# Compact low and high halves of q and v in a per-token attention kernel, placed on a block diagonal by ScalarE

## The chip, the cores and the metric

The kernel runs on one core of a Trainium2 chip. Its time is the device time of one execution in microseconds (us); lower is better. The page and the views of the trace come from one profiled execution. TensorE (PE in the rows; PEld is its weight load), VectorE (DVE), ScalarE (ACT), GpSimd (POOL) and SyncE (SP) each run an instruction queue of their own and meet at semaphores.

## What is computed

64 sequences of 96 tokens with 1024 features are built. 64 of the 96 tokens come from a state-space kernel (sums of complex powers), 32 from an embedding table. Then one block with a kind of attention and one with experts follow:

```python
h = concatenate([ssm_tokens, embedded_text], axis=1)
h = h + attn(layernorm(h)); h = h + ffn(layernorm(h))
# attn: q, k, v have 32 heads of 32 features for each token
scores = einsum("bshd,bstd->bsht", q, k) / sqrt(32)   # heads against heads of the same token
context = einsum("bsht,bstd->bshd", softmax(scores), v)
# ffn: x @ W_base.T + the two best of 8 LoRA experts of rank 8
```

So the attention is among the 32 heads of one token: for each token a 32x32 matrix of scores, and no token sees another.

## The kernel before

The 6144 rows are done in 48 steps j of 128 tokens, three (s = 0, 1, 2) in each pass of a loop with 16 passes; the first and the last pass are written out. Rows of step s=0 come from the text, the others from the state-space part, for which GpSimd makes two small matrices (`sv_gen`, lines 261 to 287) and TensorE 16 matmuls (`tokgen`, line 867).

The large matmuls are in f16 with operands split in a high and a low half: x = hi + lo. Each product is three passes (hi hi, hi lo, lo hi; line 860). A high half is a ScalarE copy to f16; a low half is a VectorE subtraction of the high one from the f32 values. `unit` (line 878) is one half of one 1024x1024 projection: 8 chunks x 3 passes = 24 matmuls with 512 columns. `project` (line 887) does units 0 to 5 of the next step: q (0, 1), k (2, 3) and v (4, 5). They alternate between two PSUM tiles `pj`, so unit u waits (line 895) until VectorE has evacuated unit u-2 with a transpose in blocks of 32 (`evac`, line 500) into `qT` or `kvT`, in which partition 32g + d holds feature d of one token of group g. `kvT` holds k first and v afterwards. `add_bias` (line 505) scales and adds the bias.

Scores (line 924) and context (line 941) use `diag`, a block-diagonal matrix of 128x128 for each of 32 groups of four tokens: the 32 columns of each token's q (or v) lie in its own quadrant, the rest is zero. ScalarE writes the high half of `diag` in four copies, one for each quadrant of 32 partitions (`diag_hi`, line 789), and VectorE the low half in four subtractions (`diag_lo`, line 512), each 32x1024. `diag` serves q for the scores and v for the context, in turn.

The order on each engine is written out by hand. In a step j:

- TensorE: scores of j; `tokgen` where s is 0 or 2; units 0 to 3 of j+1; context of j; unit 4 and three chunks of unit 5; transposes of `xn2` (line 875); the rest of unit 5; transposes of `xn1` for j+2; the router (line 959); 45 of 48 matmuls of the base weight; the transpose of `hs` (line 975); the rest and the experts (line 980).
- VectorE (`step`, line 636): softmax (lines 647 to 655), v's low quadrants 0 and 1, evacuation 0, v's low quadrants 2 and 3, the transpose of the probabilities `pT` (line 662) after GpSimd's product with 1/sum (line 336), their low half `p_lo` (line 664), evacuation 1, bias of q, statistics of a later step, evacuations 2 and 3, bias of k, transpose of the context (line 676), residual sum (679), statistics (480, 484), low half of k (684), `xn2` (line 488, after GpSimd's rstd of line 296), evacuation 4, `xn1`, low half of x2 (493), q's four low quadrants, evacuation 5, bias of v, low half of x1, and then some 16 small instructions of the router that end with `hs` (line 736).
- ScalarE (`step`, line 819): exponential (824), v's high quadrants, `h_evac` (778), high half of the probabilities (831), of k (834), of x2 (784), q's high quadrants, high half of x1, the router's exponential, `hsT`.

Before step 0 ScalarE computes sums of squares of each weight (`sum_squares`, line 760), from which GpSimd (`root_max`, line 244) and VectorE (`scale_weight`, line 550, for the fourth in line 619) find a scale, and both split the weights.

Of the kernel before, what the change touches and what calls it, by code (L numbers as in the profile page):

```python
# [15 lines left out]
F32 = mybir.dt.float32  # L16
F16 = mybir.dt.float16
I32 = mybir.dt.int32
U32 = mybir.dt.uint32
ALU = mybir.AluOpType  # L20
ACT = mybir.ActivationFunctionType
AX = mybir.AxisListType

P = 128
D = 1024
KC = D // P
NHEAD = 32
HD = D // NHEAD
G = P // 32
# [30 lines left out]
def build_kernel(nc, craw, phase, abslog, consts, ids, table, wq, wk, wv, wb, bias, gate_a, lora_b, out):  # L60
    with ExitStack() as ctx:
        def sb(name, shape, dt):
            return ctx.enter_context(nc.sbuf_tensor(name, shape, dt))
# [12 lines left out]
        biasT = sb("biasT", [P, 3, 32], F32)  # L76
        idx_all = sb("idx_all", [P, NIT], U32)
        idx_now = sb("idx_now", [P, 1], U32)
        ssq = sb("ssq", [P, 4, KC], F32)
        root = sb("root", [P, 4, KC], F32)  # L80
# [13 lines left out]
        smax = sb("smax", [P, 32], F32)  # L94
        ssum = sb("ssum", [P, 32], F32)
        srec = sb("srec", [P, 32], F32)
        moe = sb("moe", [P, 96], F32)
        midx = sb("midx", [P, 8], U32)
        hsf = sb("hsf", [P, NL], F32)
        hs2 = sb("hs2", [P, 2, NL], F16)  # L100
# [6 lines left out]
        def view(words):  # L107
            at[0] += words
            return area[:, at[0] - words:at[0]]
# [14 lines left out]
        diag = diag_words.bitcast(F16).rearrange("p (s t m) -> p s t m", s=2, m=P)  # L124
# [9 lines left out]
        qT = view(D)  # L134
        kvT = view(D)

# [36 lines left out]
        proj evac biased k_hi k_lo dq_hi dq_lo dv_hi dv_lo  # L173
# [186 lines left out]
        def _(dve):  # L360
# [129 lines left out]
            def split_lo(n, xT, hi_sem, lo_sem):  # L490

                dve.wait_ge(S[hi_sem], n + 1)
                v.tensor_tensor(xT[:, 1, :, :].rearrange("p k t -> p (k t)"), ps_t[:, :],  # L493
                                xT[:, 0, :, :].rearrange("p k t -> p (k t)"), ALU.subtract).then_inc(S[lo_sem], 1)

            def evac(n, u):

                dst = (qT, kvT, kvT)[u // 2].rearrange("p (t b) -> p b t", b=32)[:, 16 * (u % 2):16 * (u % 2) + 16, :]
                dve.wait_ge(S["proj"], 6 * n + u + 1)
                v.transpose(dst, pj[u % 2][:, :].rearrange("p (b t) -> p b t", t=32)).then_inc(S["evac"], 1)  # L500

            def add_bias(n, w):
                t3 = (qT, kvT, kvT)[w].rearrange("p (t b) -> p t b", b=32)
                dve.wait_ge(S["evac"], 6 * n + 2 * w + 2)
                v.scalar_tensor_tensor(t3, t3, QKV_DOWN, biasT[:, w, :][:, None, :].broadcast_to([P, 32, 32]),  # L505
                                       ALU.mult, ALU.add).then_inc(S["biased"], 1)

            def diag_lo(src, hi_sem, lo_sem, n, quadrants=range(G)):
                for r in quadrants:
                    q = slice(32 * r, 32 * r + 32)  # L510
                    dve.wait_ge(S[hi_sem], G * n + r + 1)
                    ins = v.tensor_tensor(diag[q, 1, :, q], src[q, :].rearrange("p (t b) -> p t b", b=32),  # L512
                                          diag[q, 0, :, q], ALU.subtract)
                if r == G - 1:
                    ins.then_inc(S[lo_sem], 1)
# [90 lines left out]
            dve.wait_ge(S["diag0"], 1)  # L606
            diag_lo(qT, "dq_hi", "dq_lo", 0)
# [10 lines left out]
            split_lo(1, x1T, "x1_hi", "x1_lo")  # L618
            scale_weight("b")
# [16 lines left out]
            def step(i, s, last):  # L636
# [20 lines left out]
                diag_lo(kvT, "dv_hi", "dv_lo", j, (0, 1))  # L657
                if more:
                    evac(j + 1, 0)
                diag_lo(kvT, "dv_hi", "dv_lo", j, (2, 3))  # L660
# [9 lines left out]
                if more:  # L670
                    for u in (2, 3):
                        evac(j + 1, u)
                    add_bias(j + 1, 1)

# [20 lines left out]
                if more:  # L695
                    diag_lo(qT, "dq_hi", "dq_lo", j + 1)
                    evac(j + 1, 5)
                    add_bias(j + 1, 2)
                if make:
                    split_lo(j + 2, x1T, "x1_hi", "x1_lo")  # L700

# [47 lines left out]
        def _(act):  # L749
# [23 lines left out]
            def h_evac(q, slot, j):  # L773

                act.wait_ge(S["tokgen_ps"], q + 1)
                if not (isinstance(j, int) and j == 0):
                    act.wait_ge(S["row_out"], 16 * j)
                a.activation(h_buf[slot], ps_t[:, :], ACT.Copy).then_inc(S["h_tok"], 1)
# [7 lines left out]
            def diag_hi(src, done):  # L786
                for r in range(G):
                    q = slice(32 * r, 32 * r + 32)
                    a.activation(diag[q, 0, :, q], src[q, :].rearrange("p (t b) -> p t b", b=32), ACT.Copy)\  # L789
                        .then_inc(S[done], 1)  # L790

# [17 lines left out]
            act.wait_ge(S["diag0"], 1)  # L809
            act.wait_ge(S["biased"], 1)  # L810
            diag_hi(qT, "dq_hi")
            act.wait_ge(S["biased"], 2)
            a.activation(kT2[:, 0, :], kvT, ACT.Copy).then_inc(S["k_hi"], 1)
            h_evac(0, 1, 0)
            sum_squares("b")
            hi_of(1, x1T, "x1t_ps", "x1_hi", 6)
            weight_hi("b")

            def step(i, s, last):
                j = 3 * i + s  # L820
                more = not (last and s == 2)
                make = s == 0 or not last
                act.wait_ge(S["ssub"], j + 1)
                a.activation(prob, prob, ACT.Exp, scale=fac[:, 3:4]).then_inc(S["sexp"], 1)  # L824
                act.wait_ge(S["scores"], j + 1)
                act.wait_ge(S["biased"], 3 * j + 3)
                diag_hi(kvT, "dv_hi")
                if make and s != 1:
                    h_evac(2 * i + 1 + s // 2, (s + 2) % 3, j)
                act.wait_ge(S["pT_d"], j + 1)  # L830
                a.activation(pT2[:, 0, :], pT, ACT.Copy).then_inc(S["p_hi"], 1)  # L831
                if more:
                    act.wait_ge(S["biased"], 3 * j + 5)
                    a.activation(kT2[:, 0, :], kvT, ACT.Copy).then_inc(S["k_hi"], 1)  # L834
                hi_of(j, x2T, "x2t_ps", "x2_hi")
                if more:
                    act.wait_ge(S["ctx_ps"], j + 1)
                    act.wait_ge(S["biased"], 3 * j + 4)
                    diag_hi(qT, "dq_hi")
                if make:  # L840
                    hi_of(j + 2, x1T, "x1t_ps", "x1_hi", 6 * j + 12)
                act.wait_ge(S["lg"], j + 1)
                a.activation(moe[:, 8:16], moe[:, 0:8], ACT.Exp, bias=moe[:, 48:49], accum_out=moe[:, 49:50])\
                    .then_inc(S["gexp"], 1)
                act.wait_ge(S["hst_ps"], j + 1)
                a.activation(hsT[:, :], ps_hs, ACT.Copy).then_inc(S["hst_sb"], 1)
# [11 lines left out]
        def _(pe):  # L858
# [52 lines left out]
            def step(i, s, last):  # L911
# [5 lines left out]
                pe.wait_ge(S["dq_lo"], j + 1)  # L917
# [17 lines left out]
                pe.wait_ge(S["dv_lo"], j + 1)  # L935
# [106 lines left out]
```

## Time and profile before

| | |
|---|---|
| Median of 3 runs | 2820.21 us (2819.73, 2820.21, 2824.07) |
| Span of the profiled execution | 2823.4 us, 50067 instructions |
| Own time of the profiled execution | not listed apart; of the three times only 2824.07 us is above its span |
| TensorE, its mean granted clock | busy 2538.1 us (90%), 0.974 |
| VectorE | busy 2233.1 us (79%), 2820 instructions |
| ScalarE | busy 798.2 us (28%), 903 instructions |
| GpSimd | busy 612.6 us (22%) |

A row of a timeline has the start, the duration, engine and line, the operation, its output and input tiles with shape and type, how many instructions are merged, and in brackets the idle time of the engine before it with what ended that. The name `area` stands for one large SBUF tensor that holds `diag`, `qT`, `kvT`, `xn`, the halves of x1, x2, k and of the probabilities, and the weights. The ends of matmuls are modelled, so neighbouring ones overlap by a little.

### The profile page before, as it was taken

Reading aid. Unit: us, or ns where it says so; the run is one execution under the profiler, and the core shown is the slowest. Engines: PE = TensorE matmul, PEld = TensorE weight load, DVE = VectorE, ACT = ScalarE, POOL = GpSimd, SP = SyncE. Lnnn points to the kernel's source line nnn. Section 1 sums busy time; section 2 is a strip of 40 time slices with the busy share of each in tenths; the row PEclk is TensorE's granted clock in tenths of the full one; section 3 lists DMA queues with packets and bytes.
Section 4 is the critical chain, followed back from the end, with each engine's and each line's share of the span. In section 5 each row is a group of like instructions: output and inputs, shape, how many; then the busy total and the mean of one; then the engine's idle time right before and its main releaser. Section 6 shows DMA issues by size and latency. Waiting matters only on the chain.

```text
span 2823.4 us, 50067 instructions
## 1 busy us (share of the span) xinstructions
PE 2538.1 (90%) x21104; PEld 1333.3 (47%) x21104; DVE 2233.1 (79%) x2820; ACT 798.2 (28%) x903; POOL 612.6 (22%) x485
## 2 busy tenths in 40 slices
PE   1469999999999999999999999999999999999995
PEld 0135545445544545454454545554454554445553
DVE  6878888787878878787887778878777887878775
ACT  4632323222222222232323222222223232222321
POOL 3331312222122222212222131222213122221200
PEclk9789999999999999999999999999999999999997
DMA  4200000000000000000000000000000000000000
GB/s 200 99 4 19 19 19 11 19 19 9 19 19 19 11 9 26 12 19 19 19 11 9 26 11 19 11 19 19 9 27 11 19 11 19 19 9 19 16 9 16
DMA packets 20933, 63.42 MB, mean 22 GB/s; under 512 B 2817, under 2 KB 11137, under 8 KB 19585
## 3 DMA queue, kind: packets, MB, share of 16 engines
q1 hardware_dynamic: 18432, 51.89, 4.9%
q0 software_dynamic: 2304, 8.39, 0.9%
q8 instruction: 187, 3.06, 0.4%
q14 instruction: 10, 0.07, 0.0%
HBM read 32.75 MB, written 27.53 MB: 21 GB/s over the span
## 4 chain that ended last, share of the span: by engine, by line
DVE 42%; PE 36%; issue 14%; ACT 7%; POOL 1%; DVEq 0%; DMA 0%; POOLq 0%; ACTq 0%
PE pj L881 23%; DVE area L512 17%; DVE area L500 5%; PE ps_s L924 4%; PE ps_c L941 4%; DVE area L493 2%; DVE area L662 2%; DVE area L649 2%; DVE smax L647 2%; DVE ssum L651 2%; ACT area L824 2%; PE ps_t L875 2%; ACT area L784 2%; ACT area L831 2%; PE pj L980 1%
## 5 line engine op out<-in xcount | busy, mean ns | idle before, releaser
L881 PE MATMUL pj<-area 128*128 128x512 f16 x9216 | 2051.6, 381 | 122.7 <-DVE area L500 91.7
L881 PEld LDWEIGHTS pj<-area 128*128 128x128 f16 x9216 | 886.0, 98 | 1194.4 <-DVE area L500 110.1
L512 DVE TENSOR_TENSOR area<-area 32x1024 f16<-32x1024 f32 x384 | 592.9, 1544 | 4.7
L336 POOL TENSOR_TENSOR area<-area,srec 128x1024 f32<-128x1024 f32 x48 | 135.3, 2819 | 1324.5 <-DVE srec L655 1324.5
L789 ACT ACTIVATE area<-area 32x1024 f16<-32x1024 f32 x384 | 403.1, 1050 | 7.0
L500 DVE STREAM_TRANSPOSE area<-pj 128x512 f32<-128x512 f32 x288 | 307.0, 1067 | 86.0 <-PE pj L881 83.6
L293 POOL TENSOR_SCALAR rs<-mv 128x1 f32<-128x1 f32 x96 | 53.5, 557 | 742.1 <-DVE mv L484 742.0
L784 ACT ACTIVATE area<-ps_t 128x1024 f16<-128x1024 f32 x96 | 98.2, 1023 | 348.4 <-PE ps_t L875 347.3
L834 ACT ACTIVATE area<-area 128x1024 f16<-128x1024 f32 x47 | 49.7, 1057 | 499.3 <-DVE area L505 499.3
L505 DVE SCALAR_TENSOR_TENSOR area<-area,biasT 128x1024 f32<-128x1024 f32 x144 | 177.1, 1230 | 5.2
L924 PE MATMUL ps_s<-area 128*128 128x32 f16 x4608 | 124.0, 178 | 37.7 <-issue 37.7
L875 PE MATMUL ps_t<-const_sb,area 128*128 128x128 f32 x768 | 103.2, 278 | 55.7 <-DVE area L488 55.7
L824 ACT ACTIVATE area<-area,fac 128x1024 f32<-128x1024 f32 x48 | 55.1, 1148 | 333.7 <-DVE area L649 333.7
L924 PEld LDWEIGHTS ps_s<-area 128*128 128x128 f16 x4608 | 122.7, 97 | 51.8 <-issue 43.7
L647 DVE TENSOR_REDUCE smax<-ps_s 128x32 f32<-128x1024 f32 x48 | 58.8, 1224 | 107.6 <-PE ps_s L924 107.6
L831 ACT ACTIVATE area<-area 128x1024 f16<-128x1024 f32 x48 | 50.7, 1057 | 328.4 <-DVE area L662 328.4
L941 PE MATMUL ps_c<-area 128*128 128x32 f16 x4608 | 122.8, 176 | 15.7 <-issue 15.7
L941 PEld LDWEIGHTS ps_c<-area 128*128 128x128 f16 x4608 | 122.4, 96 | 26.9 <-issue 15.8
L875 PEld LDWEIGHTS ps_t<-const_sb,area 128*128 128x128 f32 x768 | 87.4, 142 | 85.7 <-issue 64.2
L664 DVE TENSOR_TENSOR area<-area 128x1024 f16<-128x1024 f32 x48 | 84.3, 1756 | 53.9 <-ACT area L831 53.9
L493 DVE TENSOR_TENSOR area<-ps_t,area 128x1024 f16<-128x1024 f32 x96 | 117.2, 1221 | 12.0 <-ACT area L784 7.1
L634 DVE SCALAR_TENSOR_TENSOR area<-pj,fac,area 128x512 f32<-128x512 f32 x96 | 67.7, 747 | 73.0 <-PE pj L980 73.0
(147 smaller groups left out, 1795.4 us busy)
## 6 DMA issues: line engine op xcount, KB each, us to landing
out_rows<-area SPq DMA_DIRECT2D x48, 512.0 KB, 2.7
area<-in_wq SPq DMA_DIRECT2D x2, 2048.0 KB, 12.6
area<-in_wk SPq DMA_DIRECT2D x2, 2048.0 KB, 21.9
area<-in_wv SPq DMA_DIRECT2D x2, 2048.0 KB, 30.9
area<-in_craw SPq DMA_DIRECT2D x32, 128.0 KB, 2.1
area<-in_wb SPq DMA_DIRECT2D x2, 2048.0 KB, 10.2
power_tables<-area SPq DMA_DIRECT2D x1, 2304.0 KB, 6.9
area<-power_tables SPq DMA_DIRECT2D x32, 72.0 KB, 2.0
```

The lines of the kernel that those rows point to most:

```text
L336: g.tensor_tensor(out=p3, in0=p3, in1=srec[:, :, None].broadcast_to([P, 32, 32]), op=ALU.mult)\
L493: v.tensor_tensor(xT[:, 1, :, :].rearrange("p k t -> p (k t)"), ps_t[:, :], xT[:, 0, :, :].rearrange("p k t -> p (k t)"), ALU.subtract).th ...
L500: v.transpose(dst, pj[u % 2][:, :].rearrange("p (b t) -> p b t", t=32)).then_inc(S["evac"], 1)
L505: v.scalar_tensor_tensor(t3, t3, QKV_DOWN, biasT[:, w, :][:, None, :].broadcast_to([P, 32, 32]), ALU.mult, ALU.add).then_inc(S["biased"], 1)
L512: ins = v.tensor_tensor(diag[q, 1, :, q], src[q, :].rearrange("p (t b) -> p t b", b=32), diag[q, 0, :, q], ALU.subtract)
L647: v.tensor_reduce(smax[:, :], sc3, AX.X, ALU.max).then_inc(S["smax_d"], 1)
L784: a.activation(xT[:, 0, :, :].rearrange("p k t -> p (k t)"), ps_t[:, :], ACT.Copy).then_inc(S[done], 1)
L789: a.activation(diag[q, 0, :, q], src[q, :].rearrange("p (t b) -> p t b", b=32), ACT.Copy)\
L875: ins = t.transpose(ps_t[:, P * k:P * (k + 1)], xn[:, P * k:P * (k + 1)], ident)
L881: ins = t.matmul(dst, xT[:, x, k, :], w[:, k, y, HALF * half:HALF * (half + 1)], start=(k == 0 and a == 0), stop=(stop and k == KC - 1 and ...
L924: ins = t.matmul(ps_s[:, 32 * tt:32 * tt + 32], diag[:, x, tt, :], kT2[:, y, 32 * tt:32 * tt + 32], start=((x, y) == (0, 0)), stop=((x, y) ...
L941: ins = t.matmul(ps_c[:, 32 * tt:32 * tt + 32], diag[:, x, tt, :], pT2[:, y, 32 * tt:32 * tt + 32], start=((x, y) == (0, 0)), stop=((x, y) ...
```

## The change

A new tile `d_hi` (128x1024, f16) holds the high half of q, later of v, in compact form, written by one ScalarE copy. One VectorE subtraction over all 128 partitions writes the low half in compact form over the first half of the words of `qT` or `kvT`. ScalarE then copies both by quadrants into `diag`: 16 quadrant copies in a step, where there were 8. VectorE's 8 quadrant subtractions are gone. As v's low half now lies in `kvT`, VectorE waits for its copies before evacuation 2. Some small tiles share memory (`ssum` and `srec` with `smax`; `ssq` and `root` with `hsf`) and `moe` is shorter.

```diff
@@ tiles
+        d_hi = sb("d_hi", [P, D], F16)
+        q_lo, v_lo = (x.bitcast(F16)[:, 0:D] for x in (qT, kvT))
@@ VectorE helpers
-            def diag_lo(src, hi_sem, lo_sem, n, quadrants=range(G)):
...
+            def low_q(n):
+                dve.wait_ge(S["q_hi"], n + 1)
+                v.tensor_tensor(q_lo, qT, d_hi[:, :], ALU.subtract).then_inc(S["q_lo"], 1)
+            def low_v(n):
+                dve.wait_ge(S["v_hi"], n + 1)
+                v.tensor_tensor(v_lo, kvT, d_hi[:, :], ALU.subtract).then_inc(S["v_lo"], 1)
@@ VectorE, before the steps
-            dve.wait_ge(S["diag0"], 1)
-            diag_lo(qT, "dq_hi", "dq_lo", 0)
+            low_q(0)
...
             split_lo(1, x1T, "x1_hi", "x1_lo")
+            low_v(0)
             scale_weight("b")
@@ VectorE, step
-                diag_lo(kvT, "dv_hi", "dv_lo", j, (0, 1))
                 if more:
                     evac(j + 1, 0)
-                diag_lo(kvT, "dv_hi", "dv_lo", j, (2, 3))
...
                 if more:
+                    dve.wait_ge(S["dv_lo"], G * (j + 1))
                     for u in (2, 3):
                         evac(j + 1, u)
                     add_bias(j + 1, 1)
+                    low_q(j + 1)
...
                 if more:
-                    diag_lo(qT, "dq_hi", "dq_lo", j + 1)
                     evac(j + 1, 5)
                     add_bias(j + 1, 2)
                 if make:
                     split_lo(j + 2, x1T, "x1_hi", "x1_lo")
+                if more:
+                    low_v(j + 1)
@@ ScalarE helpers
+            def high_q(n):
+                act.wait_ge(S["biased"], 3 * n + 1)
+                a.activation(d_hi[:, :], qT, ACT.Copy).then_inc(S["q_hi"], 1)
+            def high_v(n):
+                act.wait_ge(S["biased"], 3 * n + 3)
+                a.activation(d_hi[:, :], kvT, ACT.Copy).then_inc(S["v_hi"], 1)
+            def place(part, src, done, quadrants):
+                for r in quadrants:
                     q = slice(32 * r, 32 * r + 32)
+                    a.activation(diag[q, part, :, q], src[q, :].rearrange("p (t b) -> p t b", b=32), ACT.Copy)\
                         .then_inc(S[done], 1)
+            # place_q_hi, place_q_lo, place_v_hi, place_v_lo: a wait for the compact half, then place
...
@@ ScalarE, before the steps
-            act.wait_ge(S["diag0"], 1)
-            act.wait_ge(S["biased"], 1)
-            diag_hi(qT, "dq_hi")
+            high_q(0)
             act.wait_ge(S["biased"], 2)
             a.activation(kT2[:, 0, :], kvT, ACT.Copy).then_inc(S["k_hi"], 1)
+            act.wait_ge(S["diag0"], 1)
+            place_q_hi(0)
             h_evac(0, 1, 0)
+            place_q_lo(0, range(G))
             sum_squares("b")
             hi_of(1, x1T, "x1t_ps", "x1_hi", 6)
+            high_v(0)
             weight_hi("b")
@@ ScalarE, step
+                place_v_hi(j, (0, 1))
                 act.wait_ge(S["ssub"], j + 1)
                 a.activation(prob, prob, ACT.Exp, scale=fac[:, 3:4]).then_inc(S["sexp"], 1)
-                act.wait_ge(S["scores"], j + 1)
-                act.wait_ge(S["biased"], 3 * j + 3)
-                diag_hi(kvT, "dv_hi")
+                place_v_hi(j, (2, 3))
                 if make and s != 1:
                     h_evac(2 * i + 1 + s // 2, (s + 2) % 3, j)
+                place_v_lo(j, (0,))
                 act.wait_ge(S["pT_d"], j + 1)
                 a.activation(pT2[:, 0, :], pT, ACT.Copy).then_inc(S["p_hi"], 1)
-                if more:
+                place_v_lo(j, (1, 2, 3))
+                if more:
+                    high_q(j + 1)
                     act.wait_ge(S["biased"], 3 * j + 5)
                     a.activation(kT2[:, 0, :], kvT, ACT.Copy).then_inc(S["k_hi"], 1)
+                if more:
+                    act.wait_ge(S["ctx_ps"], j + 1)
+                    place_q_hi(j + 1)
+                    place_q_lo(j + 1, (0, 1))
                 hi_of(j, x2T, "x2t_ps", "x2_hi")
                 if more:
-                    act.wait_ge(S["ctx_ps"], j + 1)
-                    act.wait_ge(S["biased"], 3 * j + 4)
-                    diag_hi(qT, "dq_hi")
+                    place_q_lo(j + 1, (2, 3))
                 if make:
                     hi_of(j + 2, x1T, "x1t_ps", "x1_hi", 6 * j + 12)
+                if more:
+                    high_v(j + 1)
@@ TensorE, step: ahead of the scores (and likewise, with dv_hi and dv_lo, ahead of the context)
-                pe.wait_ge(S["dq_lo"], j + 1)
+                pe.wait_ge(S["dq_hi"], G * (j + 1))
+                pe.wait_ge(S["dq_lo"], G * (j + 1))
```

## Rows read from the trace of the kernel before

**Rows 1.** The page, part 1: busy time, share of the span, instructions.

```profile
PE 2538.1 (90%) x21104; PEld 1333.3 (47%) x21104; DVE 2233.1 (79%) x2820; ACT 798.2 (28%) x903; POOL 612.6 (22%) x485
```

**Rows 2.** The page, part 5, whole run; then waits, 400 to 2700 us.

```profile
L881 PE MATMUL pj<-area 128*128 128x512 f16 x9216 | 2051.6, 381 | 122.7 <-DVE area L500 91.7
...
PE pj L881 <- DVE area L500: 66.0, 55, 1.8
...
PE ps_s L975 <- DVE hs L736: 21.9, 41, 0.5
```

**Rows 3.** Timeline of TensorE, 1400 to 1620 us.

```profile
1413.26 5.35 PE L881 MATMUL pj<-area 128*128 128x512 f16 x24 [1.70 <-DVE area L500]
...
1445.85 2.56 PE L924 MATMUL ps_s<-area 128*128 128x32 f16 x96
...
1451.13 15.71 PE L881 MATMUL pj<-area 128*128 128x512 f16 x72
1468.61 5.35 PE L881 MATMUL pj<-area 128*128 128x512 f16 x24 [1.77 <-DVE area L500]
...
1476.20 7.28 PE L881 MATMUL pj<-area 128*128 128x512 f16 x33
1483.48 1.06 PE L875 MATMUL ps_t<-const_sb,area 128*128 128x128 f32 x8
...
1499.68 0.23 PE L975 MATMUL ps_s<-ident,hs 128*128 128x128 f16 x1 [0.53 <-DVE hs L736]
...
1527.23 5.35 PE L881 MATMUL pj<-area 128*128 128x512 f16 x24 [1.18 <-DVE area L500]
```

**Rows 4.** Timeline of VectorE, a step s=2, 1446 to 1500 us.

```profile
1453.88 4.06 DVE L512 TENSOR_TENSOR area<-area 32x1024 f16<-32x1024 f32 x2
...
1465.53 2.08 DVE L664 TENSOR_TENSOR area<-area 128x1024 f16<-128x1024 f32 x1 [1.12 <-ACT area L831]
...
1475.12 1.22 DVE L505 SCALAR_TENSOR_TENSOR area<-area,biasT 128x1024 f32<-128x1024 f32 x1
1476.39 1.25 DVE L676 STREAM_TRANSPOSE area<-ps_c 128x1024 f32<-128x1024 f32 x1
...
1482.52 0.81 DVE L488 TENSOR_SCALAR area<-area,mv,rs 128x1024 f32<-128x1024 f32 x1 [0.80 <-POOL rs L296]
...
1486.78 4.89 DVE L512 TENSOR_TENSOR area<-area 32x1024 f16<-32x1024 f32 x4
```

**Rows 5.** Single lines, whole run: duration in ns, least, median, greatest.

```profile
L789 ACT ACTIVATE area<-area x384: 1038/1052/1057, 128.3 to 2783.6; 32x1024 f16<-32x1024 f32 x192
...
L684 DVE TENSOR_TENSOR area<-area x47: 1169/1170/1173, 206.9 to 2754.7; 128x1024 f16<-128x1024 f32 x47
...
L664 DVE TENSOR_TENSOR area<-area x48: 1224/2073/2080, 190.2 to 2791.1; 128x1024 f16<-128x1024 f32 x48
```

**Rows 6.** Timeline of ScalarE, the same step s=2.

```profile
1484.58 1.02 ACT L784 ACTIVATE area<-ps_t 128x1024 f16<-128x1024 f32 x1 [7.15 <-PE ps_t L875]
```

**Rows 7.** Timeline of GpSimd, the same step, and the product of the last step.

```profile
1465.26 1.26 POOL L287 TENSOR_TENSOR area<-area 128x512 f32<-128x512 f32 x1
...
1480.83 0.94 POOL L293 TENSOR_SCALAR rs<-mv 128x1 f32<-128x1 f32 x1 [8.34 <-DVE mv L484]
...
2782.39 2.81 POOL L336 TENSOR_TENSOR area<-area,srec 128x1024 f32<-128x1024 f32 x1 [25.86 <-DVE srec L655]
```

**Rows 8.** Stretch of step 0: busy us of each engine, PEclk, DMA share, GB/s.

```profile
183.70:186.00 2.30, 2.30 (x6) 0.85 (x7) 2.29 (x2) 0.00 (x0) 2.22 (x2) 0.53 0.00 0
```

**Rows 9.** Timelines of ScalarE and TensorE, start and step 0.

```profile
134.80 1.02 ACT L760 ACTIVATE ps_c<-area 128x1024 f32<-128x1024 f32 x1
...
183.68 7.04 PE L881 MATMUL pj<-area 128*128 128x512 f16 x24 [3.05 <-DVE area L500]
193.22 7.04 PE L881 MATMUL pj<-area 128*128 128x512 f16 x24 [2.51 <-DVE area L500]
```

**Rows 10.** Timeline of VectorE, last step.

```profile
2782.22 6.52 DVE L512 TENSOR_TENSOR area<-area 32x1024 f16<-32x1024 f32 x4
```

More of the change, by code:

```diff
@@ L76, in build_kernel @@
         biasT = sb("biasT", [P, 3, 32], F32)
+        d_hi = sb("d_hi", [P, D], F16)
         idx_all = sb("idx_all", [P, NIT], U32)
         idx_now = sb("idx_now", [P, 1], U32)
-        ssq = sb("ssq", [P, 4, KC], F32)
-        root = sb("root", [P, 4, KC], F32)
         amax = sb("amax", [P, 6], F32)
@@ L94, in build_kernel @@
         smax = sb("smax", [P, 32], F32)
-        ssum = sb("ssum", [P, 32], F32)
-        srec = sb("srec", [P, 32], F32)
-        moe = sb("moe", [P, 96], F32)
+        ssum = smax
+        srec = ssum
+        moe = sb("moe", [P, 58], F32)
         midx = sb("midx", [P, 8], U32)
         hsf = sb("hsf", [P, NL], F32)
+        ssq, root = (hsf[:, 32 * i:32 * i + 32].rearrange("p (n k) -> p n k", n=4) for i in range(2))
         hs2 = sb("hs2", [P, 2, NL], F16)
@@ L172, in build_kernel @@
         sv_done tokgen_ps h_tok stat1 rstd1 xn1 x1t_ps x1_hi x1_lo
-        proj evac biased k_hi k_lo dq_hi dq_lo dv_hi dv_lo
+        proj evac biased k_hi k_lo q_hi q_lo v_hi v_lo dq_hi dq_lo dv_hi dv_lo
         scores smax_d ssub sexp ssum_d srec_d pnorm pT_d p_hi p_lo
@@ L496, in evac @@
             def evac(n, u):
+                dve.wait_ge(S["proj"], 6 * n + u + 1)
                 dst = (qT, kvT, kvT)[u // 2].rearrange("p (t b) -> p b t", b=32)[:, 16 * (u % 2):16 * (u % 2) + 16, :]
-                dve.wait_ge(S["proj"], 6 * n + u + 1)
                 v.transpose(dst, pj[u % 2][:, :].rearrange("p (b t) -> p b t", t=32)).then_inc(S["evac"], 1)
             def add_bias(n, w):
+                dve.wait_ge(S["evac"], 6 * n + 2 * w + 2)
                 t3 = (qT, kvT, kvT)[w].rearrange("p (t b) -> p t b", b=32)
-                dve.wait_ge(S["evac"], 6 * n + 2 * w + 2)
                 v.scalar_tensor_tensor(t3, t3, QKV_DOWN, biasT[:, w, :][:, None, :].broadcast_to([P, 32, 32]),
                                        ALU.mult, ALU.add).then_inc(S["biased"], 1)
-            def diag_lo(src, hi_sem, lo_sem, n, quadrants=range(G)):
[L509 to L515, printed above, removed]
+            def low_q(n):
[4 more added lines that the diff above has]
+                v.tensor_tensor(v_lo, kvT, d_hi[:, :], ALU.subtract).then_inc(S["v_lo"], 1)
             def first_norm(n, slot, kind, q):
@@ L784, in hi_of, with place_q_hi, place_q_lo, place_v_hi @@
                 a.activation(xT[:, 0, :, :].rearrange("p k t -> p (k t)"), ps_t[:, :], ACT.Copy).then_inc(S[done], 1)
-            def diag_hi(src, done):
-                for r in range(G):
+            def high_q(n):
[6 more added lines that the diff above has]
+                for r in quadrants:
                     q = slice(32 * r, 32 * r + 32)
-                    a.activation(diag[q, 0, :, q], src[q, :].rearrange("p (t b) -> p t b", b=32), ACT.Copy)\
+                    a.activation(diag[q, part, :, q], src[q, :].rearrange("p (t b) -> p t b", b=32), ACT.Copy)\
                         .then_inc(S[done], 1)
+            def place_q_hi(n):
+                act.wait_ge(S["q_hi"], n + 1)
+                place(0, d_hi, "dq_hi", range(G))
+            def place_q_lo(n, quadrants):
+                act.wait_ge(S["q_lo"], n + 1)
+                place(1, q_lo, "dq_lo", quadrants)
+            def place_v_hi(n, quadrants):
+                act.wait_ge(S["scores"], n + 1)
+                act.wait_ge(S["v_hi"], n + 1)
+                place(0, d_hi, "dv_hi", quadrants)
+            def place_v_lo(n, quadrants):
+                act.wait_ge(S["v_lo"], n + 1)
+                place(1, v_lo, "dv_lo", quadrants)
             sum_squares("q")
@@ L933, in step @@
                         project(j + 1, u, None if first else 2 * j - 1)
-                pe.wait_ge(S["dv_lo"], j + 1)
+                pe.wait_ge(S["dv_hi"], G * (j + 1))
+                pe.wait_ge(S["dv_lo"], G * (j + 1))
                 pe.wait_ge(S["p_lo"], j + 1)
```

## The prediction

> **What bounds the kernel now.** I read the page's busy shares first. TensorE is busy for 90% of the span and VectorE for 79%, and ScalarE for 28% [rows 1]. The kernel is therefore near its TensorE work, and a faster VectorE pays only where TensorE stands idle for it. So I read next what TensorE waits for. Over the whole run, its large matmuls (line 881) waited 91.7 us for the evacuations of line 500. In the stretch from 400 to 2700 us, which holds 41 steps, that was 66.0 us, or 1.61 us a step, and the transpose of line 975 waited 21.9 us, or 0.53 us a step, for `hs` [rows 2]. These two are all that can be won in a steady step; other gaps of TensorE are not VectorE's.
>
> The TensorE timeline shows where they are [rows 3]. Ahead of unit 3, which needs evacuation 1, a step of kind s=1 waits 1.70 us, a step s=2 1.77 us and a step s=0 1.18 us. Then the context matmuls end, 33 large ones run, the `xn2` transposes follow with no gap, and 0.53 us are lost before line 975.
>
> The VectorE timeline shows the cause [rows 4]. The first two `v` subtractions by quadrants (line 512) take 4.06 us; evacuation 0 stands in the queue behind them, and evacuation 1 behind all four. The `q` subtractions take 4.89 us, and evacuation 5 and the routing chain that ends in `hs` stand behind them. The second thing to see is tight: the bias of k (line 505) ends at 1475.12 + 1.22 = 1476.34, TensorE has gone on from the context at about 1476.2, and the transpose of line 676 starts at 1476.39 with no idle time noted before it. Its chain ends with `xn2` at 1482.52 + 0.81 = 1483.33, and TensorE begins the transposes of it at 1483.48 [rows 3, 4]. There is about 0.15 us to spare.
>
> **The change, part by part.** *v subtractions.* Four quadrant subtractions (6.5 to 8.1 us) leave the path between `srec` and evacuation 1. What is late next is the probabilities: GpSimd's product starts at `srec` and takes 2.81 us [rows 7], then the transpose, ScalarE's half and `p_lo`, the first two at what a transpose of 1024 columns and a copy take, 1.25 and 1.05 us [rows 4, 5]. Counted from the end of the scores (1445.85 + 2.56 in s=2, [rows 3]), `srec` is ready at about 5.5, the product at 8.4, the transpose at 9.8 (10.4 with the token matmuls, behind evacuation 0), ScalarE's half at 11.4, `p_lo` at 13.5 at most with its dearer duration [rows 5], evacuation 1 at 14.6. TensorE wants evacuation 1 when three units are done, at 18.4 (1451.13 + 15.71 less 1448.41, [rows 3]), and in s=1, without the token matmuls, at about 16. So all of the 1.61 us goes: 46 steps (1 to 46) x 1.61 = **-74.0 us**.
>
> *q subtractions.* 4.89 us leave the path to `hs`; `low_v` is put there. It has the form of line 684, 128x1024 to f16 from SBUF, 1.17 us in all 47 [rows 5]. Evacuation 5 can't start before unit 5 has ended, so only about 3.9 of the 4.89 us is gained, and 1.17 is given back: some 2.7 us against a wait of 0.53. The wait goes: 46 x 0.53 = **-24.6 us**.
>
> *`low_q`.* This is the cost that I hold to be exposed. It stands behind the bias of k, and behind it is line 676 with the chain to `xn2`, for which TensorE's transposes wait. Bias and context end together, so no idle time covers it. Its bounds are nothing (if the context came later), 1.17 us (line 684, nearest in form and place) and 2.07 us (the median of line 664, which meets GpSimd's work) [rows 5]. I take 1.17 less the 0.15 to spare: a new wait of about 1.0 us ahead of the transposes, 46 x 1.0 = **+46 us**.
>
> What lengthens line 664 is seen in the trace: it takes 1.22 us at least, and 2.08 us where it starts at 1465.53 and GpSimd's line 287 runs from 1465.26 for 1.26 us. GpSimd is idle for 8.34 us up to 1480.83, when `low_q` would run [rows 4, 5, 7]. The Trainium skill (SBUF — State Buffer, "SBUF: two separate sides") says that a VectorE instruction with two SBUF inputs and a GpSimd instruction that reads SBUF take a shared port pair as an exclusive lock, and that the one that comes later is blocked for the other's whole length. By that rule the forecast is the same as long as GpSimd is idle at that place, and where it isn't the cost is what is left of its instruction; the row agrees with that (0.86 us more, where 0.99 was left).
>
> *ScalarE.* It goes from 8 quadrant copies a step to 16 and two whole ones: 10 x 1.05 = 10.5 us more [rows 5], some 27 us in a step of 55. Its deadlines: two copies of `v_hi` (2.1 us) before the exponential, which comes 2.5 us after the scores; three of `v_lo` (3.2 us) after its half of the probabilities, done at 14.6 where evacuation 2 can start at 16.0 at the earliest and the context reads them after 23; then from the end of the context `k_hi`, four of `q_hi` and two of `q_lo`, 1.0 + 6 x 1.07 = 7.4 us, where `x2_hi` is called for 8.2 us after it today (1484.58 less 1476.39, [rows 4, 6]) and 9.2 with the new wait. All fit. The order of the copies costs nothing in a steady step while one takes under (9.2 - 1.0)/6 = 1.37 us. The additional waits of TensorE are on semaphores long reached; I put them at nothing, hidden by queued matmuls.
>
> *Start.* In the start ScalarE is on the path: its squares of the fourth weight begin at 134.80, and step 0 hangs on the scale they give (lines 815, 244, 619). Today the four `q_hi` copies run before `k_hi`, while ScalarE would wait for it. After the change they run behind it, and four `q_lo` copies follow: 8 x 1.07 = **+8.5 us** [rows 9]. Step 0 gives back more than a usual step: it waits 3.05 and 2.51 us ahead of units 2 and 3, and both units then run 7.04 us instead of 5.35 and the granted clock is 0.53 at the first of them, near its lower level of 1.2 GHz [rows 8, 9]. New: no gap ahead of unit 2, about 1.0 ahead of unit 3: 3.05 + 1.5 + 2 x 1.69 = 7.9, plus 0.5, less 1.0 for `low_q`: **-7.5 us**. *End.* In step 47 the probabilities no longer wait for 6.52 us of subtractions but for the product of 2.81: 3.6 us earlier [rows 10, 7], of which the three `v_lo` copies behind ScalarE's half take back 2.0: **-1.6 us**.
>
> Sum: -74.0 - 24.6 + 46.0 + 8.5 - 7.5 - 1.6 = -53.2 us. The profiled execution has a span of 2823.4 us; the runs' median is 2820.2 and only the highest, 2824.1, can hold that span. 2823.4 - 53.2 = 2770.2; less the 3.2 by which the median is below, **2767 us** (1.9% faster).
>
> **The rivals.** *A: `low_q` is hidden.* TensorE has 0.15 us only, but the model of its ends may be off. Then the 46 us are not paid: 2721. Against it stands line 676, which starts right behind the bias [rows 4]. 0.06.
>
> *B: `low_q` meets GpSimd* and takes 2.07: 0.9 x 46 = 41 more, 2808. It needs a GpSimd instruction at that place, and [rows 7] show none; the lock of the Trainium skill (SBUF — State Buffer) gives the same condition. 0.06.
>
> *C: the new gap lowers TensorE's clock.* After the gap of 1.77 us 24 matmuls take 5.35 us; after the gaps of 3.05 and 2.51 us they take 7.04, 1.7 us more, with a granted clock of 0.53 at the start [rows 3, 8, 9]. A gap of 1.0 is on the safe side; it would decide beyond 1.8 to 2.5 us. In every step: +78, 2845, slower. 0.04.
>
> *D: it doesn't do what it says.* The waits for evacuations stay, as the probabilities' chain takes the subtractions' place. For it: this chain is as long as GpSimd's product and three handovers. Against: 1.4 us of room in the tightest step. 2767 + 74 = 2841, with half of them 2804. 0.04.
>
> *E, on the other side: ScalarE becomes the bound.* Place: between context and `x2_hi`, seven instructions. If a quadrant copy from the compact f16 halves took 2.1 us instead of 1.05 (no row shows a source of that kind at this size), `x2_hi` would come 13.6 us after the context instead of 9.2, `x2_lo` would be about 3.4 us late for TensorE, and each step would pay it: +156, 2923. It decides from 1.37 us a copy. Against: 384 copies lie between 1038 and 1057 ns, and the whole-height one of line 784 takes as long [rows 5, 6]. 0.05.
>
> **How the numbers follow.** The forecast has 0.75; its own range is 2750 to 2785 (a wait of 0.7 to 1.3 us at the transposes makes 28 us, start and end some 5). With B the range reaches to 2808 and holds 0.81. About 0.2% (5.6 us) is what a measurement of this kernel can tell from no change. Faster: 0.75 + 0.06 + 0.06 = 0.87. Half of D lies near no change: 0.02. Slower: C, E and the rest of D: 0.11.
>
> **What would show it.** In the changed profile: VectorE's share near 66%, ScalarE's near 47%; no wait of line 881 on line 500 in steady steps; none of line 975 on `hs`; a new wait of line 875 on line 488 of about 1.0 us in 46 steps; ScalarE's squares of the last weight at about 143; three steps in some 3.6 us less than now. A wait of line 875 near 0 is A, near 1.9 B; a granted clock under 1.00 behind it C; waits on line 500 D; copies above 1.37 us and waits on line 493 E. The prediction is wrong if the median is outside 2750 to 2808.

## The result, and the profile after

The changed kernel takes 2746.5 us (median of 4 runs, 2742.8 to 2749.7), the one before 2820.7 us. The ratio is 0.9735, with an interval of 0.9721 to 0.9749: 74 us or 2.65% faster. The forecast was 2767 us, 53 us faster, with a range down to 2750. The direction was right, and the waits came and went where they were named; the size missed the range by 3.5 us.

Part 1 of the changed kernel's page, to be laid beside [rows 1], and two groups of part 5:

```profile
PE 2518.5 (92%) x21104; PEld 1342.1 (49%) x21104; DVE 1758.8 (64%) x2532; ACT 1310.1 (48%) x1383; POOL 495.4 (18%) x485
...
L799 ACT ACTIVATE area<-area 32x1024 f16<-32x1024 f16 x384 | 404.8, 1054 | 9.4
L337 POOL TENSOR_TENSOR area<-area,smax 128x1024 f32<-128x1024 f32 x48 | 91.7, 1911 | 1292.0 <-DVE smax L655 1292.0
```

VectorE lost 474 us of work and ScalarE gained 512, yet the kernel became shorter by 76 us of span (2823.4 to 2747.6). Neither share of busy time tells what the change was worth.

The waits of the changed kernel from 400 to 2630 us, in the columns of [rows 2]:

```profile
PE ps_t L910 <- DVE area L489: 39.3, 41, 1.0
...
DVE area L494 <- ACT area L785: 1.5, 10, 0.2
```

TensorE's waits for evacuations and for `hs` are gone from the list. One of about 0.96 us a step has come, by the transposes (now line 910) for `xn2` (now line 489). VectorE waits for ScalarE's high halves (line 785) ten times, 0.2 us at most, and TensorE is not delayed by it.

TensorE's timeline of a step s=2, with the loop's boundary at its end, to be laid beside [rows 3]:

```profile
1404.73 2.56 PE L960 MATMUL ps_s<-area 128*128 128x32 f16 x96
1407.22 2.86 PE L902 MATMUL ps_t<-area 128*64 128x256 f32 x16
1410.01 20.89 PE L916 MATMUL pj<-area 128*128 128x512 f16 x96
1430.74 2.56 PE L978 MATMUL ps_c<-area 128*128 128x32 f16 x96
1433.14 7.28 PE L916 MATMUL pj<-area 128*128 128x512 f16 x33
1441.41 1.06 PE L910 MATMUL ps_t<-const_sb,area 128*128 128x128 f32 x8 [0.99 <-DVE area L489]
...
1456.92 0.22 PE L1012 MATMUL ps_s<-ident,hs 128*128 128x128 f16 x1
...
1461.67 2.72 PE L960 MATMUL ps_s<-area 128*128 128x32 f16 x96 [3.03 <-issue]
1464.33 4.48 PE L902 MATMUL ps_t<-area 128*64 128x256 f32 x16
```

Here the reader should subtract starts, not add up idle times. From the scores to the 33 matmuls there are 1433.14 - 1404.73 = 28.41 us, and before 1476.20 - 1445.85 = 30.35: 1.94 us less, where the idle time that went was 1.77. From the transposes to `hs` there are 15.51 us, and before 16.20: 0.69 less, where 0.53 of idle time went. From the 33 matmuls to the transposes 8.27 against 7.28: 0.99 more, with 0.99 of idle time. So a wait that went gave 0.16 to 0.17 us more than its idle time.

VectorE in the same step, to be laid beside [rows 4]:

```profile
1432.06 1.23 DVE L506 SCALAR_TENSOR_TENSOR area<-area,biasT 128x1024 f32<-128x1024 f32 x1
1433.20 1.22 DVE L511 TENSOR_TENSOR area<-area,d_hi 128x1024 f16<-128x1024 f32 x1
1434.34 1.24 DVE L676 STREAM_TRANSPOSE area<-ps_c 128x1024 f32<-128x1024 f32 x1
...
1440.46 0.81 DVE L489 TENSOR_SCALAR area<-area,mv,rs 128x1024 f32<-128x1024 f32 x1 [0.80 <-POOL rs L297]
```

`low_q` (line 511) stands between the bias of k and the transpose of the context, back to back, and the chain to `xn2` starts that much later.

### The profile page after: what moved, and what is told of

Read it like the earlier page. It is cut to its first block, busy times and chain, and to the rows that moved or that the text cites. A ratio compares the mean times of both kernels' runs of the same rounds, so it can differ in the third digit from the quotient of the medians.

```text
span 2747.6 us, 50274 instructions
## 1 busy us (share of the span) xinstructions
PE 2518.5 (92%) x21104; PEld 1342.1 (49%) x21104; DVE 1758.8 (64%) x2532; ACT 1310.1 (48%) x1383; POOL 495.4 (18%) x485
## 3 DMA queue, kind: packets, MB, share of 16 engines
q8 instruction: 187, 3.06, 0.5%
## 4 chain that ended last, share of the span: by engine, by line
PE 73%; DVE 17%; issue 4%; POOL 3%; ACT 1%; DMA 0%; POOLq 0%; DVEq 0%; SPq 0%; ACTq 0%
PE pj L916 59%; PE ps_s L960 4%; PE ps_t L902 3%; PE ps_t L910 3%; DVE stat L481 2%; DVE area L679 2%; DVE area L506 2%; DVE area L676 2%; DVE area L501 2%; DVE area L511 2%; POOL rs L294 2%; PE pj L1017 1%; DVE area L489 1%; PE ps_s L996 1%; POOL rs L297 1%
## 5 line engine op out<-in xcount | busy, mean ns | idle before, releaser
L799 ACT ACTIVATE area<-d_hi 32x1024 f16<-32x1024 f16 x384 | 403.9, 1052 | 219.4 <-PE ps_s L960 212.4
L799 ACT ACTIVATE area<-area 32x1024 f16<-32x1024 f16 x384 | 404.8, 1054 | 9.4
L337 POOL TENSOR_TENSOR area<-area,smax 128x1024 f32<-128x1024 f32 x48 | 91.7, 1911 | 1292.0 <-DVE smax L655 1292.0
L865 ACT ACTIVATE area<-area 128x1024 f16<-128x1024 f32 x47 | 49.7, 1057 | 408.3 <-DVE area L506 408.3
L506 DVE SCALAR_TENSOR_TENSOR area<-area,biasT 128x1024 f32<-128x1024 f32 x144 | 191.5, 1330 | 5.2
L881 ACT ACTIVATE hsT<-ps_s 128x128 f16<-128x128 f16 x48 | 13.3, 277 | 290.7 <-PE ps_s L1012 290.7
L960 PEld LDWEIGHTS ps_s<-area 128*128 128x128 f16 x4608 | 122.9, 97 | 52.5 <-issue 44.4
L978 PEld LDWEIGHTS ps_c<-area 128*128 128x128 f16 x4608 | 122.4, 96 | 24.4 <-issue 13.3
L902 PE MATMUL ps_t<-area 128*64 128x256 f32 x512 | 106.6, 433 | 27.0 <-POOL area L288 27.0
L647 DVE TENSOR_REDUCE smax<-ps_s 128x32 f32<-128x1024 f32 x48 | 58.7, 1224 | 108.4 <-PE ps_s L960 108.4
L481 DVE BATCH_NORM_STATS2 stat<-area 128x6 f32<-128x512 f32 x192 | 123.1, 682 | 7.8 <-ACT area L779 4.0
```

Source lines behind the costliest of these rows:

```text
L481: ins = v.bn_stats(stat[:, w, 6 * k:6 * k + 6], h_buf[slot][:, HALF * k:HALF * (k + 1)])
L799: a.activation(diag[q, part, :, q], src[q, :].rearrange("p (t b) -> p t b", b=32), ACT.Copy)\
L902: ins = t.matmul(ps_t[64 * r:64 * r + 64, 256 * i4:256 * i4 + 256], s_mat[:, (r * NI + i4) * NCH:(r * NI + i4 + 1) * NCH], v_mat[:, 256 * ...
L960: ins = t.matmul(ps_s[:, 32 * tt:32 * tt + 32], diag[:, x, tt, :], kT2[:, y, 32 * tt:32 * tt + 32], start=((x, y) == (0, 0)), stop=((x, y) ...
L978: ins = t.matmul(ps_c[:, 32 * tt:32 * tt + 32], diag[:, x, tt, :], pT2[:, y, 32 * tt:32 * tt + 32], start=((x, y) == (0, 0)), stop=((x, y) ...
```

## The experiments

Eight kernels ran, each compared with the kernel before on the same chip. "The changed kernel" is the one above; edits are against it.

**low_q moved into idle time.**

```diff
-                    for u in (2, 3):
-                        evac(j + 1, u)
+                    evac(j + 1, 2)
+                    low_q(j + 1)
+                    evac(j + 1, 3)
                     add_bias(j + 1, 1)
-                    low_q(j + 1)
```

> Theory (low_q is exposed behind the bias of k): moved between evacuations 2 and 3, where VectorE of the changed kernel stands idle for 4.1 us, it costs nothing. The wait of TensorE's transposes for xn2 (0.96 us a step) goes, 46 x 0.97 = 45 us less than the changed kernel, about 2701 us, ratio 0.958 to the kernel before. Rival (the xn2 chain is bound by something else, GpSimd's rstd or the residual, and low_q only happens to stand there): the wait stays, 2746 us, ratio 0.974.

Measured: 2698.7 us, ratio 0.9574 (0.9558 to 0.9590), 45 us under the changed kernel by the ratios. The wait is gone, and TensorE's matmuls run from start to end of a step without one. The timeline shows TensorE around the place where the wait stood, in a step s=0; the new place of `low_q` on VectorE stands below it:

```profile
1465.11 2.55 PE L978 MATMUL ps_c<-area 128*128 128x32 f16 x96
1467.52 7.28 PE L916 MATMUL pj<-area 128*128 128x512 f16 x33
1474.79 1.06 PE L910 MATMUL ps_t<-const_sb,area 128*128 128x128 f32 x8
```

```profile
1460.13 1.07 DVE L501 STREAM_TRANSPOSE area<-pj 128x512 f32<-128x512 f32 x1 [1.29 <-PE pj L916]
1461.05 1.20 DVE L511 TENSOR_TENSOR area<-area,d_hi 128x1024 f16<-128x1024 f32 x1
1465.31 1.09 DVE L501 STREAM_TRANSPOSE area<-pj 128x512 f32<-128x512 f32 x1 [3.06 <-PE pj L916]
```

So the exposed term of the forecast was real, and it was a matter of one instruction's place: in the new one VectorE still has 3.06 us of idle time behind it.

**The dose: a second subtraction of that form.**

```diff
                     add_bias(j + 1, 1)
+                    dve.wait_ge(S["q_hi"], j + 2)
+                    v.tensor_tensor(pT.bitcast(F16)[:, 0:D], qT, d_hi[:, :], ALU.subtract).then_inc(S["spare_d"], 1)
                     low_q(j + 1)
+                    dve.wait_ge(S["spare_d"], j + 1)
```

> The dose: one more subtraction of the same form ahead of low_q. Theory (exposed in full, clock untouched): the wait grows from 0.97 to about 2.15 us, 46 x 1.17 = 54 us more than the changed kernel, 2800 us, ratio 0.993. Rival (a gap of 2.1 us lowers TensorE's clock for what follows): up to 1.7 us a step on top, 2880 us, ratio 1.02. If low_q were covered: 2746 us.

Measured: 2823.6 us, ratio 1.0016 (1.0007 to 1.0026), 77 to 79 us over the changed kernel where 54 were expected. Both theories hold in part. Most steps of kind s=1 are 1.14 us longer than the changed kernel's, as by the dose; 5 of the 16 are 2.8 us longer. The timeline shows two neighbouring steps, and the windows behind it the mean granted clock (the first number after the five engines) over their 15 matmuls:

```profile
1421.36 1.09 PE L913 MATMUL ps_t<-const_sb,area 128*128 128x128 f32 x8 [2.04 <-DVE area L489]
1422.29 5.09 PE L919 MATMUL pj<-area 128*128 128x512 f16 x15
...
1477.96 1.07 PE L913 MATMUL ps_t<-const_sb,area 128*128 128x128 f32 x8 [2.12 <-DVE area L489]
1478.86 3.40 PE L919 MATMUL pj<-area 128*128 128x512 f16 x15
```

```profile
1422.30:1427.20 4.90, 4.90 (x17) 1.89 (x15) 2.04 (x2) 3.13 (x3) 0.00 (x0) 0.65 0.00 0
1478.90:1482.10 3.20, 3.20 (x18) 1.48 (x15) 2.04 (x2) 2.99 (x3) 0.00 (x0) 1.00 0.00 0
```

After an idle time of 2.04 us the granted clock was 0.65 in the mean over the next 4.9 us, so for a part of them at its lower level of 1.2 GHz, and the 15 matmuls took 1.69 us longer; after one of 2.12 us, 56 us later, it stayed at 1.00 and they did not. The changed kernel takes 3.40 us for the same 15 behind its wait of 0.99. Over steps 1 to 46 the clock fell at this wait 15 times. The waits of these 46 steps are together 52.5 us longer than the changed kernel's, and 15 x 1.7 = 25.5 us on top make 78; the two profiles differ by 74.0 us there. So the point from 1.8 to 2.5 us at which rival C decides fits, and so does its price of 1.7 us, but at waits of 2.0 to 2.4 us it was paid in a third of the steps and not in all; the wait of 1 us did not reach it.

**v alone.** q keeps its quadrants (`diag_hi` and `diag_lo` at their old places, before step 0 too), v has the compact halves. The edit in the steps:

```diff
-                    low_q(j + 1)
...
                 if more:
+                    diag_lo(qT, "dq_hi", "dq_lo", j + 1)
                     evac(j + 1, 5)
...
-                    high_q(j + 1)
...
-                    place_q_hi(j + 1)
-                    place_q_lo(j + 1, (0, 1))
                 hi_of(j, x2T, "x2t_ps", "x2_hi")
                 if more:
-                    place_q_lo(j + 1, (2, 3))
+                    diag_hi(qT, "dq_hi")
```

> Compact halves for v alone, q as before. Theory (a wait costs its idle time and about 0.17 us more): the waits for evacuations go, 1.84 us a step; q's subtractions of 4.9 us stay and low_v is added ahead of the routing chain, so the wait for hs grows by about 1.2 us. Net 0.65 us a step, 30 us, with start and end 8 more: 2783 us, ratio 0.986. Rival (the two parts add up independently, q's part being worth 0.53 us less 1.0 us): v alone would be faster than both together, 1.6 us a step, about 2740 us, ratio 0.971.

Measured: 2785.3 us, ratio 0.9877 (0.9860 to 0.9893). Evacuations are not waited for, and `hs` is, for 1.81 us where it was 0.53 [rows 3]:

```profile
1461.82 9.88 PE L925 MATMUL pj<-area 128*128 128x512 f16 x45
1473.51 0.23 PE L1021 MATMUL ps_s<-ident,hs 128*128 128x128 f16 x1 [1.81 <-DVE hs L745]
```

**q alone.** v keeps its quadrants, q has the compact halves. The edit in the steps, VectorE's and then ScalarE's:

```diff
+                diag_lo(kvT, "dv_hi", "dv_lo", j, (0, 1))
                 if more:
                     evac(j + 1, 0)
+                diag_lo(kvT, "dv_hi", "dv_lo", j, (2, 3))
...
-                    dve.wait_ge(S["dv_lo"], G * (j + 1))
...
-                if more:
-                    low_v(j + 1)
...
-                place_v_hi(j, (2, 3))
+                act.wait_ge(S["scores"], j + 1)
+                act.wait_ge(S["biased"], 3 * j + 3)
+                diag_hi(kvT, "dv_hi")
...
-                place_v_lo(j, (1, 2, 3))
...
-                if more:
-                    high_v(j + 1)
```

> Compact halves for q alone, v as before. Theory: waits for evacuations stay, the wait for hs goes (0.70 us a step), the wait for xn2 comes (0.97 us): +0.27 us a step, +12 us, and the start's longer ScalarE queue +3: about 2835 us, ratio 1.005. Rival (idle time alone is the price): +0.44 us a step, +20 us and +3: 2844 us, ratio 1.008. Rival (low_q hidden here, since VectorE's other stalls give room): 2790 us, ratio 0.989.

Measured: 2842.4 us, ratio 1.0083 (1.0067 to 1.0100): slower than the kernel before, and 7 us above the expectation. The median fits the rival that counts idle time alone (2844), but the steps don't. From scores to scores a step s=1 takes 53.20 us against 52.85 before, 0.35 more. Its waits are 0.33, 1.72 and 0.90 us, the first ahead of unit 2, against 0.28, 1.70 and 0.53 before, and idle time alone gives 0.44. Over steps 1 to 46 the profiles differ by 14.1 us, where the theory has 12 and the rival 20. The medians differ by 23.0. Of the 9 us between, 3.6 are step 0 (87.60 us against 84.01) and 1.2 the end behind the last scores (50.42 against 49.20). The other 4 us stay open; the scatter of the start, told below, is of that size.

```profile
1411.92 5.35 PE L923 MATMUL pj<-area 128*128 128x512 f16 x24 [0.33 <-DVE area L501]
1418.99 5.35 PE L923 MATMUL pj<-area 128*128 128x512 f16 x24 [1.72 <-DVE area L501]
...
1434.77 1.09 PE L917 MATMUL ps_t<-const_sb,area 128*128 128x128 f32 x8 [0.90 <-DVE area L489]
```

The parts don't add up: v alone gives 34 us and q alone costs 23, so their sum is 11, and both together give 74. Compact v pays fully only with compact q behind it, since `low_v` goes onto the path to `hs`, where q's 4.9 us still stand if q is left as it was.

**The start's order.**

```diff
             high_q(0)
+            act.wait_ge(S["diag0"], 1)
+            place_q_hi(0)
             act.wait_ge(S["biased"], 2)
             a.activation(kT2[:, 0, :], kvT, ACT.Copy).then_inc(S["k_hi"], 1)
-            act.wait_ge(S["diag0"], 1)
-            place_q_hi(0)
             h_evac(0, 1, 0)
-            place_q_lo(0, range(G))
             sum_squares("b")
             hi_of(1, x1T, "x1t_ps", "x1_hi", 6)
             high_v(0)
+            place_q_lo(0, range(G))
```

> Only the start differs from the changed kernel: q_hi's copies ahead of k_hi, q_lo's copies behind the squares of the fourth weight. Theory (the start's ScalarE queue is on the path, but GpSimd's maximum can't begin before some 6 us after its rstd): the squares begin 8.6 us earlier, step 0 about 5 us earlier: 2741 us, ratio 0.9718 against 0.9735 for the changed kernel. Rival (prediction's term, all 8.5 us are on the path): 2738 us. Rival (hidden): 2746 us.

Measured: 2734.3 us, ratio 0.9706 (0.9693 to 0.9719), 8 us under the changed kernel by the ratios, with intervals of 4 us on each. These intervals don't part the full term from the 5 us of the theory, but the traces do. They are laid beside each other from one operation of GpSimd, its second on the third weight's maximum, ahead of which the work is the same: to the scores of step 1 it is 108.12 us here (102.43 to 210.55) and 116.11 in the changed kernel (105.20 to 221.31), 8.0 us less. That is nearly the full term of 8.5, and the theory, which left 5 us of it, fell. ScalarE's order moves not the squares alone: the evacuation of the first token tile (line 779) comes earlier too, and with it GpSimd's rstd, behind which its maximum stands. In the trace the maximum (139.26) starts where the squares end (139.13).

```profile
128.76 1.01 ACT L779 ACTIVATE area<-ps_t 128x1024 f32<-128x1024 f32 x1
129.66 1.02 ACT L761 ACTIVATE ps_c<-area 128x1024 f32<-128x1024 f32 x1
```

```profile
131.87 0.19 POOL L294 TENSOR_SCALAR rs<-mv 128x1 f32<-128x1 f32 x1 [12.89 <-DVE mv L485]
132.14 0.57 POOL L297 TENSOR_TENSOR rs<-rs,powers 128x1 f32<-128x1 f32 x1
139.26 0.40 POOL L246 PARTITION_ALL_REDUCE hsf<-hsf  x1 [6.55 <-ACT ps_c L761]
```

**Both moves together.** The edits of the first and of the last experiment.

> low_q between evacuations 2 and 3 and the start's order together. If both terms are independent: 2698.7 less 5 = about 2694 us, ratio 0.9555.

Measured: 2689.7 us, ratio 0.9547 (0.9534 to 0.9560). That is 53 us under the changed kernel by the ratios, the sum of 45 and 8: the two terms add up. This version takes 4.5% less than the kernel before and 1.9% less than the changed one.

**ScalarE's room.** Two, and then four, more quadrant copies between context and `x2_hi`, in each step (the edit of the first; the second has range(4)).

```diff
                     place_q_hi(j + 1)
+                    act.wait_ge(S["dq_hi"], G * (j + 2))
+                    for r in range(2):
+                        q = slice(32 * r, 32 * r + 32)
+                        a.activation(diag[q, 0, :, q], d_hi[q, :].rearrange("p (t b) -> p t b", b=32), ACT.Copy)
```

> Two more quadrant copies of ScalarE (2.13 us and a short wait) between context and x2_hi in each step. ScalarE stood idle 1.80 us before x2_hi, and x2_lo is done 0.75 us before TensorE asks for it. Theory (both count as room, 2.5 us): no cost, 2746 us, ratio 0.974. Prediction's rival E as written (cost from the end of ScalarE's own idle time on): 0.35 us or more a step, 16 us, 2763 us, ratio 0.979.

> Four more copies there (4.27 us). Theory: 4.3 less 2.5 of room = 1.8 us a step late, 46 x 1.8 = 83 us, 2829 us, ratio 1.003, with TensorE waiting for x2_lo; if q_lo's last copies and x1_hi shift with it, something more. Rival (ScalarE has room of a whole step's share, it is busy for 48% only): 2746 us, ratio 0.974.

Measured: two are free, 2743.8 us, ratio 0.9741 (0.9726 to 0.9756). Four cost the whole gain, 2831.7 us, ratio 1.0049 (1.0034 to 1.0064), 88 us over the changed kernel. TensorE then waits for `x2_lo` (line 494) before it writes the same PSUM tile with the next transposes, 1.77 us in this step:

```profile
1426.54 3.40 PE L920 MATMUL pj<-area 128*128 128x512 f16 x15
1431.71 1.09 PE L914 MATMUL ps_t<-const_sb,area 128*128 128x128 f32 x8 [1.77 <-DVE area L494]
```

An engine that is busy for 48% of the span had room for two more copies at this place, and not for four.

## Why the prediction missed, point by point

**What bounds the kernel** held: what was won in the steady steps were TensorE's waits for VectorE, and none for an evacuation or for `hs` is left in steps 1 to 46. So rival D, by which the waits for evacuations stay, is out. **v's term and q's term** held in kind. Their size is the step that failed: "So all of the 1.61 us goes: 46 steps (1 to 46) x 1.61" and "46 x 0.53" took the idle time as the price of a wait. (The second product is 24.4; the 24.6 comes from the unrounded 21.9/41.) The idle times themselves were read well: over steps 1 to 46 they add up to 73.6 and 24.5 us. The price is higher, and the runs give it by a sum that closes. With no wait, a step s=1 takes 49.81 us from scores to scores, and a step s=2 of the first pass, which has no loop boundary, 52.76 (`low_q` moved). To these I add the idle times, 0.17 for each wait ahead of `pj` matmuls or of `hs`, and ahead of the `xn2` transposes 0.10 in a step s=1 and nothing in a step s=2. The 0.17 and the 0.10 are fitted to the six rows, and the same for all kernels:

| Kernel, step | Waits (idle us) | Sum | Measured |
|---|---|---|---|
| before, s=1 | 0.28, 1.70, 0.53 | 49.81 + 2.51 + 3 x 0.17 = 52.83 | 52.85 |
| before, s=2 | 1.77, 0.53 | 52.76 + 2.30 + 2 x 0.17 = 55.40 | 55.41 |
| changed, s=1 | 0.90 (`xn2`) | 49.81 + 0.90 + 0.10 = 50.81 | 50.81 |
| changed, s=2 | 0.99 (`xn2`) | 52.76 + 0.99 = 53.75 | 53.76 |
| v alone, s=1 | 1.81 | 49.81 + 1.81 + 0.17 = 51.79 | 51.79 |
| q alone, s=1 | 0.33, 1.72, 0.90 (`xn2`) | 49.81 + 2.95 + 2 x 0.17 + 0.10 = 53.20 | 53.20 |

The step s=1 without a wait (`low_q` moved: 1381.76 - 1331.95 = 49.81), and the one before the change up to the scores of [rows 3] (1445.85 - 1392.99 = 52.86) with its first wait:

```profile
1331.95 2.56 PE L960 MATMUL ps_s<-area 128*128 128x32 f16 x96
...
1381.76 2.55 PE L960 MATMUL ps_s<-area 128*128 128x32 f16 x96
```

```profile
1392.99 2.56 PE L924 MATMUL ps_s<-area 128*128 128x32 f16 x96
...
1406.20 5.35 PE L881 MATMUL pj<-area 128*128 128x512 f16 x24 [0.29 <-DVE area L500]
```

The modelled ends show why. Large matmuls that follow without a wait start some 0.16 us before the end noted for the one ahead: in the timeline after, 1410.01 + 20.89 = 1430.90, and the context starts at 1430.74. A wait's idle time counts from the noted end, so it leaves that overlap out. At the transposes there is next to no overlap to lose, 1467.52 + 7.28 = 1474.80 against a start at 1474.79.

Steps 1 to 46 waited 61 times for evacuations (45 ahead of unit 3, 16 ahead of unit 2) and 46 times for `hs`: 107 x 0.17 = 18.2 us more than forecast. So v's term was worth 73.6 + 61 x 0.17 = 84 us and not 74.0, and q's 24.5 + 46 x 0.17 = 32 us and not 24.6. From the scores of step 1 to those of step 47 the profiles differ by 2546.65 - 2478.47 = 68.2 us; the forecast had 52.6, and 70.8 with that term.

The 2.6 us left over lie at the loop's 13 boundaries. TensorE stands idle there for 2.7 to 3.2 us, 0.7 us more in all after the change. The clock is low behind it (granted 0.50, below), so that `tokgen` takes 4.48 us in the timeline after instead of 2.86, and other matmuls of the step are slower too. Before, these 13 steps s=0 took 55.46 to 55.60 us, and the wait ahead of unit 3 was the shorter the more the clock had cost (0.28 to 1.77 us). After, no wait takes it up, and they took 54.08 to 55.54. Their mean fell by 0.77 us, where the waits by the price above give 0.92; in the 13 steps that makes 2.0 us. Two other kernels with the same waits in these steps (the start's order, and two more copies) took 2473.8 and 2473.7 us over the same stretch, so single executions differ by more than these 2.6 us.

```profile
1464.30:1466.50 2.20, 2.20 (x10) 1.27 (x8) 2.03 (x2) 2.04 (x2) 0.00 (x0) 0.50 0.03 7
```

**`low_q`** was right in mechanism and size: exposed, with a wait of 0.89 to 1.00 us, and worth 45 us when it was moved. Its subtraction meets no GpSimd work (rival B): 1216 to 1219 ns in all 48. GpSimd's product with 1/sum took 2.81 us while VectorE's two-input subtractions ran beside it [rows 4, 7], and takes 1.91 us in the changed kernel, where none does. This agrees with the exclusive lock of the Trainium skill (SBUF — State Buffer, "SBUF: two separate sides"), and shows it from GpSimd's side. In the kernel with compact q alone, which keeps v's quadrant subtractions at that place, the product takes 2.83 us, and with compact v alone 1.91. The forecast took 2.81 for that product; TensorE waited for it in no steady step.

```profile
L511 DVE TENSOR_TENSOR area<-area,d_hi x48: 1216/1218/1219, 129.6 to 2675.4; 128x1024 f16<-128x1024 f32 x48
```

**ScalarE** had the room that was given, and more than its own deadline says. Copies from f16 take 1.05 us like those from f32. The point at which rival E decides was put a little too early: 1.37 us a copy leaves 1.8 us in all, and two more copies (2.1 us) cost nothing, as `x2_lo` too has room before TensorE asks for it. Four more (4.2 us) did not fit.

**The start** was forecast at +8.5 and -7.5, together +1.0; between the profiles the scores of step 1 come 6.2 us earlier (221.31 against 227.55). I can account for the 7.2 us between in three parts. The first, 3.2 us, is scatter of the start. GpSimd's second operation on the third weight's maximum begins at 108.40 us in the profile before and at 105.20 after, and over all ten profiles of this study between 101.3 and 108.4, with the same work ahead of it; the profile before was at its far end. Counted from that operation, ScalarE's squares start 8.7 us later (35.14 against 26.40), 0.2 more than forecast. The second part, 3.1 us, is room that the forecast overlooked: GpSimd's maximum starts only 5.6 us later (44.84 against 39.22). Before the change it began at 147.62, 3.35 us after the squares' end, so the squares were not what it waited for last; now it begins at 150.04, 0.1 us after their end. The last 1.1 us are step 0's, from the softmax to the next scores, which gained 8.6 instead of 7.5. By the price above its waits too were taken too small; no run isolates this. **The end** gave 1.4 us where 1.6 were forecast.

Together, in the profiles, the miss is 15.6 us in the steps and 7.2 in start and step 0, less 0.2 at the end: 75.8 measured against 53.2. Without the 18.2 us of the waits' price the rest of the miss would have stayed inside the range. Two smaller slips: three steps in 1.14 us less each are 3.4 us and not the 3.6 that the prediction names (it was 4.4), and some 5 us for start and end were too few, as the scatter of the start alone is up to 7. The range was too narrow on the side of a gain. It gave bounds to each new cost and none to the price of the waits that would go, the two largest terms of the sum.

## What to carry to other kernels

Take the price of a wait from starts: from a fixed instruction before it to one behind it, in a step with the wait and in one without it. Idle time noted before an instruction leaves out the overlap that is lost, 0.17 us a wait here, and for a wait of 0.5 us that is a third on top. When work is taken off one engine, look at what is put back and where: `low_q` cost 45 us behind the last evacuation's bias and nothing between two evacuations, one evacuation and one bias earlier in the same queue. And test parts together as well as alone: one half of this change was a loss by itself.

## What the runs showed of the hardware that I had not expected

- Idle times of TensorE of the same length ended both ways: after 2.04 us the clock fell (0.65 over the next 4.9 us) and after 2.12 us it stayed at 1.00. In steps 1 to 46 of all ten profiles it fell at no wait of 1.8 us or less; it fell at waits of 2.03 to 2.68 us and at the idle times of some 3 us at the loop's boundary, at neither of them every time.
- GpSimd's product of 128x1024 f32 took 2.81 us beside VectorE's two-input instructions on 32 partitions and 1.91 us without them, so a third of its time was the neighbour's. In the step of [rows 4] it starts at 1454.05, while two of them run from 1453.88 on.
- The first 110 us of the same work differed by up to 7 us between executions, mostly in idle time of GpSimd behind its all-reduces, for which the profile names no releaser. A change worth a few us in the start can't be read from the absolute times of two profiles, only from a moment behind this scatter on.
